# Where the routed rows are added, and when each output chunk is stored

## What was changed

The adds of routed rows move from behind the norms of chunks 4 to 7 (two each) to ahead of the norms: chunks 0 to 5 each ahead of their own norm, chunks 6 and 7 both ahead of the norm of chunk 6. They stand in front of the wait for the FFN's result. `sum_ready` is now raised by the last instruction of each chunk's norm, so each chunk is stored behind its own norm. The drain behind the norm is gone.

```diff
             def add_routed(j):
                 dve.wait_ge(gathered[j * GROUPS // XCHUNKS], 16 * TG8 * K)
                 dst = x_tm[:, j * CT:(j + 1) * CT, :]
-                dve.tensor_tensor(dst, dst, routed[:, j * CT:(j + 1) * CT, :], ALU.add).then_inc(sum_ready, 1)
+                dve.tensor_tensor(dst, dst, routed[:, j * CT:(j + 1) * CT, :], ALU.add)
 
             dve.wait_ge(ln2_in, 16)
             for j in range(XCHUNKS):
+                if j < XCHUNKS - 1:
+                    add_routed(j)
+                if j == XCHUNKS - 2:
+                    add_routed(j + 1)
                 dve.wait_ge(f2_ps, j + 1)
...
                 for t in range(CT):
                     dst = x_tm[:, j * CT + t, :]
-                    dve.scalar_tensor_tensor(dst, ft[j % 2][:, t, :], rstd[:, t:t + 1], dst, ALU.mult, ALU.add)
-                dve.drain()
-
-                if j >= XCHUNKS // 2:
-                    add_routed(2 * j - XCHUNKS)
-                    add_routed(2 * j - XCHUNKS + 1)
+                    ins = dve.scalar_tensor_tensor(dst, ft[j % 2][:, t, :], rstd[:, t:t + 1], dst, ALU.mult, ALU.add)
+                ins.then_inc(sum_ready, 1)
+
```

## The computation

```python
x = L0_attn_x                      # (4, 1024, 128) float32
xn = _layernorm(x, axis=-1)
x = x + _L0_attn_ref(xn, ...) + _L0_ffn_ref(xn, ...)

# _L0_attn_ref: two grouped convolutions, four linear-attention layers, then
f = gelu(h @ W1 + b1) @ W2 + b2
return layernorm(f + h, ln2_g, ln2_b)

# _L0_ffn_ref: a mixture of 64 experts, 6 for each token, and a shared expert
routed = jnp.einsum('eti,ehi,te->th', h, ed_w, comb)
return (shared + routed).reshape(B, S, H)
```

## Baseline

| what | us |
|---|---|
| median of 3 runs | 740.2 (738.6 to 740.54) |
| the profiled execution's own time | 736.39 |
| its span in the profile | 734.6 |
| VectorE busy in the span | 513.6 (70%) |
| TensorE matmul busy in the span | 641.1 (87%) |
| GpSimd busy with the gathers (L505) | 284.8 |
| adds of routed rows (L909), first and last start | 705.8 and 730.8 |
| output stores (L460), first and last start | 706.5 and 731.6 |
| output store, issue to landing | 2.3 to 2.7 |

### Profiler output for the unedited kernel

How to read it: one execution, slowest core, us unless ns; L and a number is a source line. 1 busy time by engine, 2 the same in 40 slices (tenths; PEclk the granted TensorE clock), 3 DMA queues, 4 the chain that set the end, 5 groups by cost and what they waited for, 6 DMA issues and landing times.

```text
span 734.6 us, 15721 instructions
## 1 busy us (share of the span) xinstructions
PE 641.1 (87%) x4568; PEld 512.2 (70%) x4569; DVE 513.6 (70%) x1806; ACT 366.0 (50%) x749; POOL 492.9 (67%) x417
## 2 busy tenths in 40 slices
PE   0799878717999699999999996999999999998991
PEld 0743443215778699999999995777777777765771
DVE  5999669482677666666666664577778787846676
ACT  0653235412666455555555553565666555576330
POOL 1140677775777777771588888888878888888700
PEclk9999999957999999999999999999999999999997
DMA  9999999776113388887799984322213232233312
GB/s 302 192 140 404 156 354 357 245 296 262 51 49 109 122 267 269 263 266 235 244 255 251 249 213 95 38 34 36 44 45 37 34 37 37 34 37 37 38 38 78
DMA packets 71769, 114.68 MB, mean 156 GB/s; under 512 B 10658, under 2 KB 42660, under 8 KB 68772
## 3 DMA queue, kind: packets, MB, share of 16 engines
q1 hardware_dynamic: 41508, 88.76, 39.9%
q0 software_dynamic: 30208, 25.29, 18.5%
HBM read 55.02 MB, written 58.98 MB: 155 GB/s over the span
## 4 chain that ended last, share of the span: by engine, by line
PE 79%; DVE 10%; ACT 6%; issue 2%; DVEq 2%; DMA 1%; SPq 0%; ACTq 0%
PE bank L1473 10%; PE bank L1454 10%; PE bank L1314 8%; PE bank L1297 6%; PE bank L1446 5%; PE bank L1366 4%; PE bank L1149 4%; PE bank L1376 4%; PE bank L1367 4%; PE bank L1388 3%; PE bank L1207 3%; PE bank L1462 2%; PE bank L1179 2%; PE bank L1352 2%; PE bank L1169 2%
## 5 line engine op out<-in xcount | busy, mean ns | idle before, releaser
L505 POOL DMA_INDIRECT xn_r<-rows_out,addr x192 | 284.8, 1483 | 77.6 <-issue 58.2
L491 POOL DMA_INDIRECT rows_in<-xn_r,addr x192 | 190.4, 991 | 57.9 <-issue 51.2
L1454 PE MATMUL bank<-arena,u 128*128 x640 | 85.2, 276 | 0.3 <-ACT u L1106 0.3
L1473 PE MATMUL bank<-arena,u 128*128 x640 | 85.5, 277 | 0.0
L1473 PEld LDWEIGHTS bank<-arena,u 128*128 128x128 f32 x640 | 78.6, 194 | 0.3 <-issue 0.2
L1454 PEld LDWEIGHTS bank<-arena,u 128*128 128x128 f32 x640 | 78.3, 193 | 0.6 <-issue 0.6
L1106 ACT ACTIVATE u<-bank 128x512 f32<-128x512 f32 x80 | 47.7, 597 | 59.7 <-PE bank L1446 59.6
L870 DVE TENSOR_TENSOR u<-u,bank 128x256 f32<-128x256 f32 x80 | 33.6, 420 | 58.7 <-ACT u L1114 56.0
L1314 PE MATMUL bank<-u 128*128 128x130 f32 x512 | 64.3, 287 | 8.6 <-DVE u L775 8.6
L1314 PEld LDWEIGHTS bank<-u 128*128 128x128 f32 x512 | 62.7, 202 | 9.1 <-DVE u L775 9.1
L1297 PE MATMUL bank<-h_fm,w 128*128 128x512 f32 x128 | 62.6, 612 | 1.4 <-ACT u L1011 1.4
(11 more groups left out here) (178 smaller groups left out, 1222.8 us busy)
## 6 DMA issues: line engine op xcount, KB each, us to landing
rows_in<-arena SPq DMA_DIRECT2D x20, 1032.0 KB, 16.4
u<-rows_in SPq DMA_DIRECT2D x80, 258.0 KB
rows_out<-u SPq DMA_DIRECT2D x80, 256.0 KB
arena<-in_wgu SPq DMA_DIRECT2D x1, 4096.0 KB, 13.7
arena<-in_wed SPq DMA_DIRECT2D x1, 4096.0 KB, 24.0
arena<-x_pairs SPq DMA_DIRECT2D x16, 255.5 KB, 11.6
rows_in<-xn_r,addr POOLq DMA_INDIRECT x192
xn_r<-rows_out,addr POOLq DMA_INDIRECT x192, 3.2
```

What stands on the lines that cost most here:

```text
L491: pool.indirect_dma_start(xs[p][:, :], bass.IndirectOffsetOnAxis(addr[:, q:q + 1].bitcast(U32), 0), xn_w[:, t, :], None).then_inc(scattere ...
L505: pool.indirect_dma_start(routed[:, t, :], None, ys[p][:, :], bass.IndirectOffsetOnAxis(addr[:, q:q + 1].bitcast(U32), 0), compute_op=ALU. ...
L1454: ins = pe.matmul(bank[2 + b][:, t * P:(t + 1) * P], xT[b][:, t * P:(t + 1) * P], wgu_sb[:, bass.ds(expert(r, t), 1), :].rearrange("p a v ...
L1473: ins = pe.matmul(bank[6 + b][:, t * P:(t + 1) * P], hT[b][:, t * P:(t + 1) * P], wed_sb[:, bass.ds(expert(r, t), 1), :].rearrange("p a v ...
```

## A guess before measuring

The prediction took VectorE to bound the kernel from chunk 6 on. Two add pairs of 1.29 us leaving the path gave 740.2 - 2.6 = 737.6 us, range 736.1 to 739.2 us.

## Measured

Faster: a run takes 0.71% less time than it did.

The changed kernel took 733.73 us (median of 8 runs, 731.73 to 737.59) against 739.87 us before (8 runs, 738.6 to 740.54): ratio 0.9929, 95% interval 0.9905 to 0.9953, that is 6.1 us less. The prediction was 737.6 us with a range of 736.1 to 739.2. The single times of either kernel form two groups some 3.6 us apart, and the two medians fell in different groups (the experiments show it).

The account below looks back on a forecast made before the run.

Parts of the forecast that it names:

- What bounds the end: From chunk 6's norm on, VectorE runs without a pause from 715.36 us; all it executes then lies on the path.
- The moved adds cost nothing where they went: Ahead of the norms: single adds fit VectorE's idle time, shortest wait 1.11 us; the pair leaves chunk 6's start unchanged.
- The gathers come early enough: Gathers of routed rows: the last is issued at 694.4 us, lands by 699.2 us; its adds stand at about 714 us.
- the way to a slower kernel: Stores from about 668 us delay the last 15 or so gathers, adds 8.6 us later, about 746 us; slower: 0.03.
- The size of the tail, 2 x 1.29 = 2.6 us: After chunk 6's norm starts, two add pairs of 1.29 us each leave the path, which loses 2.6 us.
- earlier stores were not in its way: At the end of the kernel, the last store stays on the path with the same size, not delayed by earlier stores.
- The time it was taken from, 740.2 us, and the range: Whole kernel: 2.6 us off 740.2 us gives 737.6 us, range 736.1 to 739.2; three earlier times spread over 1.9 us.

## Looking back

### Why the prediction was right in its mechanism and missed the time

Main cause: two pairs of adds of routed rows, which VectorE had executed between the last two norms and ahead of the last store, left the path to the end. In the traces this shortens the stretch from the start of chunk 6's norm to the end from 19.2 to 16.0 us, by 3.2 us. With the pairs put back and the other half of the change kept, the stretch was 19.0 us; with the whole change and the stores held back to their old times it was 16.0 us. Over all runs the change was worth 3.1 us in each of the two groups that the times form. The first comparison's 6.1 us is these 3.2 us and 2.9 us more that the runs put down to the stage ahead of the experts, which the change does not touch: all 8 times of before lay in the upper group and 5 of the 8 times after in the lower one.

- **What bounds the end** (VectorE, from the norm of chunk 6 on): right. The stretch became shorter by what VectorE no longer executes there.
- **The moved adds cost nothing where they went**: right. The single adds lie in VectorE's waits for TensorE; the tightest, ahead of chunk 3, still had 0.55 us of wait left. With the pair ahead of chunk 6, the norms of chunks 5 and 6 stand 8.15 us apart, 8.14 us before. That place has no room left: without a pair VectorE waited 1.19 us for TensorE there, and with it the chain of waits runs through VectorE and the pair from chunk 5's norm on.
- **The gathers come early enough**: right. They were issued as before, 1.54 us each, the last at 693.3 us, some 21 us before its adds. So the way to a slower kernel, stores that hold up gathers, did not occur. Its price was also mis-summed: 15 gathers at 1.46 us more each against 14.8 us of slack give 7.1 us, not 8.6 us, and some 744.7 us.
- **The size of the tail, 2 x 1.29 = 2.6 us**: too small; it measured 3.2 us. With its gap a pair is worth 1.37 to 1.38 us, which makes 2.75 us. The step "earlier stores were not in its way" failed by another 0.33 us: before, the last two stores were issued 0.6 us apart and VectorE's last instruction stood 3.04 us ahead of the end; with the last store alone it was 2.71 us, and with both add pairs back behind the norms 3.04 us again. The 256 KB stores, which SyncE issues, landed after a median of 2.3 us when issued singly and 2.6 us in pairs. The Trainium skill, DMA: Bandwidth & Descriptors, section "Anatomy of one DMA — SWDGE (gpsimd) path", gives about 2.0 us for a transfer's fixed part and 436 GB/s for its bytes, fitted to transfers that GpSimd issues; by it 256 KB would take an estimated 2.6 us. The single stores here came in 0.3 us below that. The last 0.14 us is a pause inside chunk 7's norm that was also gone with the adds put back.
- **The time it was taken from, 740.2 us, and the range**: this is the step that put the result outside of 736.1 to 739.2 us. The three times of before were taken for the whole spread of the program. They all came from the upper of two groups (means 736.3 and 740.0 us over 72 runs), and the profiled execution, 736.39 us, stood in the table of before as a warning: 3.8 us below the median, more than the forecast gain. The median after, 733.73 us, came from the lower of its groups, with a mean of 733.2 us over 15 of 29 runs; the mean of the upper one, 736.9 us, lies inside the range, so which group the median came from was chance. With 9 new runs of the changed kernel, 5 in the lower group, against 29 of before, 11 in the lower, the ratio was 0.9932 (0.9905 to 0.9958), 5.4 us. With 12 more, 5 in the lower group, against 23, 9 in the lower, it was 0.996 (0.9942 to 0.9978), 3.0 us.
- **What makes the groups** is shown as to place only: in eight traces the experts start at 248.1 to 249.4 us where the device time is in the lower group and at 252.2 to 254.5 us where it is in the upper one. The granted clock has a part in it: over the first 140 us it was 0.99 to 1.00 of full speed in the four traces of the lower group and 0.89 to 0.98 in the four of the upper one. In two executions of the same changed kernel, the chain of waits has the same 12 matmuls like this, in the lower group:

```profile
124.13 5.81 PE bank L1150 x12
```

and in the upper group, where the granted clock was 0.74 from 127 to 140 us instead of 1.00 (0.50 from 130 to 134 us, which is the lower of its two levels, 1.2 and 2.4 GHz), though TensorE had waited 1.67 us for ScalarE just before in both:

```profile
127.89 8.95 PE bank L1150 x12
```

These 3.1 us account for about half of the 6.4 us between the two starts of the experts. The Trainium skill, TensorE: Matmul & The Clock Gate, section "What's actually happening", says that the number of matmuls at the lower clock differs between runs of one kernel. The two traces agree: the same 12 matmuls took 5.81 us in one and 8.95 us in the other. The rest was lost ahead of them, as their starts 3.8 us apart show: from 38 to 54 us matmuls took longer too (12 of them 8.59 us instead of 5.79 us), but the rows give a granted clock of 1.00 there in both. So the clock is not shown to be the only cause; one execution in the upper group had 0.98 over its first 140 us.

### What to carry to other kernels

An operation whose inputs are ready early, and which stands behind the last producer, is worth its whole duration and its gap, here 1.37 us a pair, once it moves into an earlier wait of the same engine; count also what its absence does to the last transfer. Before a gain of half a per cent is predicted or believed, look at the single times and at the profiled execution's own time: where they form groups further apart than the gain, compare group with group, or the stretch of the trace that the change touches, since a median can jump by the distance of the groups.

### What was not expected of the hardware

One program's times form two groups some 3.6 us apart on one core, and the difference is made in the first 250 us, where the granted clock varies between executions (0.89 to 1.00 over the first 140 us): two executions of the changed kernel differed by 6.4 us there, and by 0.02 us in the last 16 us. A stretch at the lower clock can also fall in a stage that is otherwise steady: in the first trace of the changed kernel the granted clock was 0.91 from 640 to 660 us (1.00 in the first trace of before), after TensorE had waited 0.43 and 0.37 us for ScalarE, as it did before, and the way from the experts to chunk 6's norm took 467.9 us instead of 466.3 us. And where a 256 KB store followed another one by 0.6 us, the end stood 3.04 us behind VectorE's last instruction, 0.33 us more than where the last store was issued alone.
